# An attention and expert layer on one core: last schedule and last full tiles in another order, logits centred while the root forms, a third-order root step, and idle products on TensorE

## Chip, cores and metric

One core of a Trainium2 chip. The metric is the device time of the kernel in microseconds. The kernel is one instruction stream for each engine: TensorE (PE), VectorE (DVE), ScalarE (ACT), GpSimd (POOL) and SyncE (SP), which meet at semaphores.

## The reference

Two layers on x of 2 x 2048 tokens of 128 numbers. The first is an attention without softmax; the second sends each token to one of eight experts.

```python
x = x + attn(_layernorm(x), ...)
#   q, k l2-normalised per head (16 heads of 8), v = x @ w_v
#   resonance = 0.5 + 0.5 * tanh((q.k - 0.27) * 15)
#   fused = (resonance * gate_q * gate_k) @ v ; fused @ w_o + b_o
x = x + ffn(_layernorm(x), ...)
logits = t @ switch_w + switch_b
route_prob_max = max(softmax(logits)) ; routes = argmax(...)
y = gelu(t @ w1[e] + b1[e]) @ w2[e] + b2[e]      # e = routes, 8 experts, 128 -> 512 -> 128
out = y * route_prob_max
```

## The kernel before

The 4096 tokens are eight chunks of 512. A long loop of 683 units does the attention: in each unit TensorE makes three score tiles (`scores`, L1606), ScalarE turns them into three tiles of a ring with one sigmoid (`resonate`, L614), and TensorE multiplies them with the values into an accumulator (`values`, L1624) that VectorE takes at the end of each block (`take_block`, L949 and L951). Beside it, at fixed units (`at_unit`), TensorE does small jobs through one PSUM bank, `misc`: projecting and turning the next chunk, and for a finished chunk `wo`, `lnt` (turn the rows), `logits` and `rank`. VectorE works them off in one hand-written order.

Roots are formed on VectorE by `rsqrt`: an integer guess and then Newton steps, each operation linked to the next by a semaphore (`link`). There is a root for the factors of a chunk's layer norm, one on 128 elements a partition for the head norms (`inverse_norms`), and one on four elements in `offsets`, for the rows after attention.

`post_parts` holds the routing of a chunk: `residual`, `offsets` (root, row shift `mean_rs`, offset of the logits `lg_off`), `turned_rows`, `logits` (logits from PSUM, maximum, difference for the tanh, one-hot route), `shares` (softmax share from ScalarE's tanh, L620), and `ranks` (slot of each token). GpSimd then stores the rows of the chunk into a DRAM table sorted by expert (`store_rows`, L522 and L526). `schedule` decides, from the counts of tokens so far, which expert and which slots each of 39 tiles of 128 tokens has. Tiles 0 to 15 are worked off within the loop, in gaps of the engines (`loop_turn`, `loop_up`, `loop_gate`).

The rest stands after the loop. A tile is fetched by SP (`fetch`, L429), turned by TensorE (`turn_rows`, L1664), copied by VectorE (`take_turned`, L1388), multiplied up (`up`, L1680), given its gelu by ScalarE (`gelu_from_bank` L656, or `gelu_tile` L663 behind VectorE's bias, L1381), multiplied down (`down`, L1689), finished by VectorE (`finish_tile`, L1395 and L1118) and stored by GpSimd (L515). ScalarE copies the expert's weights into place (`stage_late`, L645 and L646). Tiles 16 to 20 (`IN_LOOP` to `FULL` - 1) are those that can be scheduled before the last chunk is routed; tiles 21 to 38 need the last schedule and the rows of the last chunk. In this stretch every engine follows an order written by hand; the diff shows the places.

## Time and profile before

| | |
|---|---|
| Time, median of 3 runs | 1056.17 us (1056.07 to 1056.96) |
| The profiled execution: its time | 1057.68 us |
| Its span, first to last instruction | 1055.9 us |
| ScalarE busy | 982.7 us, 93% |
| TensorE busy | 935.8 us, 89% |
| VectorE busy | 409.4 us, 39% |
| GpSimd busy | 101.5 us, 10% |
| Mean granted TensorE clock | 0.978 |

Busy shares are over the whole span. The loop ends at about 976 us of it; the last part, in which the engines take turns, reads differently, so the rows further down are taken by stretch.

### The profile page before, as it was taken

To read this page: it belongs to the slowest core of one execution; us is meant where nothing else is said; L and a number is where in the kernel's file an instruction comes from. 1 tells how busy PE (TensorE), PEld (TensorE's weight loads), DVE (VectorE), ACT (ScalarE), POOL (GpSimd) and SP (SyncE) were. 2 spreads that over 40 slices of the span, in tenths; PEclk is the share of its full clock that TensorE was granted. 3 is DMA by queue.
4 is the path that set the end of the run, shared out by engine and by line. 5 is a ranking of instruction groups with operands and counts; after the bars stand their busy time and mean duration, and the time that the engine had idled before them with its cause. 6 is when DMAs were issued, how large, how long until landed. Compare 5 with 4: busy or idle time off the path is not lost.

```text
span 1055.9 us, 19017 instructions
## 1 busy us (share of the span) xinstructions
PE 935.8 (89%) x7515; PEld 305.3 (29%) x7515; DVE 409.4 (39%) x1300; ACT 982.7 (93%) x809; POOL 101.5 (10%) x145
## 2 busy tenths in 40 slices
PE   3898999998899989998999988899999989999595
PEld 3222322222222212221222222133222322233595
DVE  7465354632244215330434213233422233232764
ACT  1899999899999999999999999999999999999574
POOL 2000000001000000100010000201021100311333
PEclk8899999899999999999999999999999999999888
DMA  5200000000000000000200000200000000900131
GB/s 131 63 2 2 1 1 2 1 1 21 2 6 17 1 1 1 21 1 1 85 22 1 2 1 1 61 9 16 8 27 7 4 4 1 251 22 7 41 86 28
DMA packets 30936, 25.29 MB, mean 24 GB/s; under 512 B 8169, under 2 KB 28270, under 8 KB 30848
## 3 DMA queue, kind: packets, MB, share of 16 engines
q1 hardware_dynamic: 27632, 17.62, 6.3%
q0 software_dynamic: 2784, 6.33, 1.8%
q8 instruction: 59, 0.97, 0.4%
q14 instruction: 29, 0.24, 0.1%
q10 hardware_dynamic: 432, 0.13, 0.0%
HBM read 12.33 MB, written 12.20 MB: 23 GB/s over the span
## 4 chain that ended last, share of the span: by engine, by line
ACT 38%; issue 28%; PE 27%; DVE 6%; POOL 0%; ACTq 0%; DVEq 0%; POOLq 0%
ACT ring L614 36%; PE psum L1624 13%; PE psum L1606 5%; PE psum L1680 2%; PE psum L1689 2%; PE psum L1438 1%; DVE ft L951 1%; ACT work L625 1%; PE psum L1580 0%; PE psum L1450 0%; PE psum L1476 0%; DVE work L756 0%; PE psum L1542 0%; PE psum L1570 0%; DVE nt_a L702 0%
## 5 line engine op out<-in xcount | busy, mean ns | idle before, releaser
L614 ACT ACTIVATE ring<-psum 128x1536 f32<-128x1536 f32 (+1 forms) x683 | 927.1, 1615 | 15.1 <-PE psum L1606 14.9
L1624 PE MATMUL psum<-ring,vw 128*32 128x512 f32 x4096 | 549.9, 609 | 21.9 <-DVE ft L951 16.6
L1606 PE MATMUL psum<-qm,kw 32*128 32x512 f16 x2048 | 268.6, 387 | 58.0 <-ACT ring L614 55.8
L1606 PEld LDWEIGHTS psum<-qm,kw 32*128 32x128 f16 x2048 | 66.4, 91 | 516.6 <-ACT ring L614 489.7
L1624 PEld LDWEIGHTS psum<-ring,vw 128*32 128x32 f32 x4096 | 81.9, 108 | 141.3 <-issue 129.7
L951 DVE SCALAR_TENSOR_TENSOR ft<-psum,own_rows,ft 128x512 f32<-128x512 f32 x40 | 30.0, 750 | 164.6 <-PE psum L1624 164.5
L515 POOL DMA_INDIRECT out_dram<-fo,fr x39 | 38.1, 977 | 288.3 <-DVE fo L1118 274.9
L522 POOL COPY rows<-tok_i 128x4 int32<-128x4 int32 x8 | 1.5, 193 | 637.7 <-DVE slot_i L1042 637.7
L1105 DVE COPY work<-psum 128x128 f32<-128x128 f32 x18 | 5.3, 292 | 83.5 <-PE psum L1574 83.4
L1125 DVE TENSOR_TENSOR work<-psum,work 128x512 f32<-128x512 f32 x16 | 11.1, 692 | 58.9 <-PE psum L1580 58.9
L526 POOL DMA_INDIRECT slot_rows<-rows,slot_i x32 | 31.9, 998 | 9.8 <-issue 7.3
L756 DVE SCALAR_TENSOR_TENSOR work<-psum,rs,qk_beta 128x256 f32<-128x256 f32 x32 | 13.9, 479 | 47.2 <-PE psum L1438 46.7
L1680 PE MATMUL psum<-work 128*128 128x128 f32 x184 | 29.0, 307 | 2.6 <-DVE work L1388 2.6
L1689 PE MATMUL psum<-work 128*128 128x128 f32 x184 | 26.3, 289 | 5.5 <-ACT work L656 5.0
L1680 PEld LDWEIGHTS psum<-work 128*128 128x128 f32 x184 | 24.9, 211 | 6.6 <-DVE work L1388 5.7
L1689 PEld LDWEIGHTS psum<-work 128*128 128x128 f32 x184 | 24.1, 205 | 5.9 <-ACT work L656 5.2
L828 DVE COPY kw<-psum 128x1024 f16<-128x1024 f16 x16 | 11.0, 691 | 33.6 <-PE psum L1476 33.4
L645 ACT ACTIVATE work<-kw 128x512 f32 x21 | 13.3, 632 | 9.2 <-DVEq L1410 5.1
L1438 PE MATMUL psum<-wqk_g,work 128*128 128x256 f32 x64 | 19.6, 436 | 1.4 <-ACT work L588 0.8
L663 ACT ACTIVATE work<-work 128x512 f32<-128x512 f32 x18 | 11.3, 629 | 10.0 <-DVE work L1381 10.0
L832 DVE COPY qm<-psum 128x1024 f16<-128x1024 f16 x14 | 9.7, 691 | 27.2 <-PE psum L1466 27.1
L1476 PE MATMUL psum<-ident,work 128*128 128x128 f16 x128 | 10.6, 232 | 9.8 <-DVE work L794 9.8
(199 smaller groups left out, 661.3 us busy)
## 6 DMA issues: line engine op xcount, KB each, us to landing
slot_rows<-pad_rows SPq DMA_DIRECT2D x8, 645.0 KB, 9.5
fr<-slot_rows SPq DMA_DIRECT2D x39, 129.0 KB, 2.1
xres<-in_L_attn_x_dram SPq DMA_DIRECT2D x8, 256.0 KB, 4.7
experts<-in_L_ffn_w_dram SPq DMA_DIRECT2D x8, 256.0 KB, 3.2
kw<-in_L_ffn_w_dram SPq DMA_DIRECT2D x8, 256.0 KB, 4.3
out_dram<-fo,fr POOLq DMA_INDIRECT x39, 2.3
experts<-in_L_ffn_b_dram SPq DMA_DIRECT2D x32, 0.5 KB, 2.5
experts<-in_L_ffn_b_dram SPq DMA_DIRECT2D x8, 64.0 KB, 3.1
```

The costliest lines, as they stand in the source:

```text
L515: pool.indirect_dma_start(out_tok[:, :], bass.IndirectOffsetOnAxis(ap=fr[:, r, TOKEN:RW].bitcast(I32), axis=0), fo[:, r % WORK_BUFS, :], None,
L526: pool.indirect_dma_start(slot_rows[:, :], bass.IndirectOffsetOnAxis(ap=slot_i[:, t:t + 1], axis=0), rows[:, t, :], None).then_inc(rows_st ...
L614: act.activation(ring[:, r0:r0 + n, :], psum[:, b0:b0 + n, :], ACT.Sigmoid, scale=SHARP / SPLIT ** 2, bias=-SHARP * THRESHOLD).then_inc(si ...
L645: act.activation(fw1[:, r, :], w1_all[:, bass.ds(e * F, F)], ACT.Copy)
L663: act.activation(fg[:, x % 2, :], fh[:, x % 2, :], ACT.Gelu_apprx_tanh).then_inc(gelu_ready, 1)
L756: last = dve.scalar_tensor_tensor(qk[:, :, tile, :], bank[:, t * 2 * D:(t + 1) * 2 * D].rearrange("p (a d) -> p a d", a=2), rs[:, 1, lo + ...
L951: dve.scalar_tensor_tensor(sums, acc, own_rows[:, g:g + 1], sums, ALU.mult, ALU.add).then_inc(acc_free, 1)
L1438: last = pe.matmul(bank[:, t * 2 * D:(t + 1) * 2 * D], turned_x[:, tile * P:(tile + 1) * P], wqk_g[:].rearrange("p a d -> p (a d)"), start ...
L1606: last = pe.matmul(psum[:, u % BUFS * UNIT + t % UNIT, :], kw[rows_j, at:at + P], qm[rows_j, s % Q_SLOTS, g, :], start=True, stop=True, ti ...
L1624: last = pe.matmul(acc[QR * j:QR * (j + 1), :], vw[:, at:at + QR], ring[:, slot_of[q * HG + j], :], start=(q in block_of), stop=(q + 1 in ...
L1680: last = pe.matmul(psum[:, 2 + x % 2, f * P:(f + 1) * P], fw1[:, x % WORK_BUFS, f * P:(f + 1) * P], ftt[:, x % 2, :], start=True, stop=True)
L1689: last = pe.matmul(psum[:, 4 + x % 2, 0:D], fg[:, x % 2, f * P:(f + 1) * P], fw2[:, x % WORK_BUFS, f, :], start=(f == 0), stop=(f == FC - 1))
```

## The change

Six edits, all without a new buffer or DMA:

- `rsqrt` does one Newton step of second order and one of third order (four operations) in place of three of second order. Its caller can hand it one operation to issue between the two.
- The logits are made as (raw - mean x column sum) x root + bias, so that `centre_logits` needs no root, and it frees the bank. In the last chunk it is issued between the two steps of the root; in all others it stands after `turned_rows`.
- `shares` writes the reciprocal of the sum directly, without the maximum of the exponentials (which is one).
- ScalarE no longer waits for the last schedule between tile 19's and tile 20's gelu: the stagings of tiles 21 and 22 stand behind the last full tile.
- VectorE copies tile 19's turned rows before the offsets; TensorE does `up(19)` ahead of the last `rank`. Ahead of `down(20)` TensorE does twenty products of the identity with itself into the accumulator bank, which nothing reads.
- `store_rows` copies the token numbers before it waits for the slots.

```diff
             def store_rows(c):
-                pool.wait_ge(row_ready, c + 1)
                 pool.tensor_copy(rows[:, :, TOKEN:RW]...).then_inc(tok_copied, 1)
                 pool.wait_ge(tok_copied, c + 1)
+                pool.wait_ge(row_ready, c + 1)
...
-            act.wait_ge(mean_ready, NCH)
+            act.wait_ge(mean_ready, 1)
...
             for x in range(IN_LOOP + 2, FULL):
                 gelu_from_bank(x)
-                if x + 2 == FULL:
-                    act.wait_ge(sched_ready, 3)
-                stage_late(x + 2)
+                if x + 2 < FULL:
+                    stage_late(x + 2)
+            act.wait_ge(sched_ready, 3)
+            stage_late(FULL)
+            stage_late(FULL + 1)
...
-                for _ in range(3):
-                    link(dve.scalar_tensor_tensor(t, y, -0.5, y, ALU.mult, ALU.mult))
-                    link(dve.tensor_tensor(u, t, a, ALU.mult))
-                    link(dve.scalar_tensor_tensor(y, u, 1.5, y, ALU.add, ALU.mult))
+                link(dve.scalar_tensor_tensor(t, y, -0.5, y, ALU.mult, ALU.mult))
+                link(dve.tensor_tensor(u, t, a, ALU.mult))
+                link(dve.scalar_tensor_tensor(y, u, 1.5, y, ALU.add, ALU.mult))
+                if between is not None:
+                    between()
+                link(dve.scalar_tensor_tensor(t, y, CUBIC, y, ALU.mult, ALU.mult))
+                link(dve.tensor_tensor(u, t, a, ALU.mult))
+                link(dve.scalar_tensor_tensor(t, u, -1.25 / CUBIC, u, ALU.add, ALU.mult))
+                link(dve.scalar_tensor_tensor(y, t, 1.875, y, ALU.add, ALU.mult))
...
+                def centre_logits():
+                    full("logits", c)
+                    dve.tensor_tensor(lg[:], misc[:, 0:TPC * E].rearrange("p (t e) -> p t e", e=E), lg_off[:],
+                                      ALU.subtract).then_inc(misc_free, 1)
...
-                    dve.tensor_scalar(mv[:, at, 0], mv[:, at, 0], 0.5, None, ALU.mult)
+                    link(dve.tensor_scalar(mv[:, at, 0], mv[:, at, 0], 0.5, None, ALU.mult))
+                    dve.tensor_tensor(lg_off[:], mv[:, at, 0:1].to_broadcast([P, TPC, E]),
+                                      sw_sum[:].unsqueeze(1).to_broadcast([P, TPC, E]), ALU.mult)
...
                 def logits():
-                    full("logits", c)
-                    dve.tensor_tensor(lg[:], misc[...], rs[...], ALU.mult).then_inc(misc_free, 1)
                     dve.wait_ge(misc_free, misc_no["logits", c] + 1)
-                    link(dve.tensor_tensor(lg[:], lg[:], lg_off[:], ALU.add))
+                    link(dve.tensor_tensor(lg[:], lg[:], rs[...], ALU.mult))
+                    link(dve.tensor_tensor(lg[:], lg[:], swb[...], ALU.add))
...
-                    dve.tensor_reduce(lmax[:], ex[:], AX.X, ALU.max)
-                    link(dve.reciprocal(esum[:], esum[:]))
-                    dve.tensor_tensor(rows[:, :, PROB:TOKEN], lmax[:].unsqueeze(2), esum[:].unsqueeze(2), ALU.mult)
+                    dve.reciprocal(rows[:, :, PROB], esum[:])
...
             residual()
             turned_rows()
             take_turned(IN_LOOP + 2)
-            offsets()
+            take_turned(IN_LOOP + 3)
+            offsets(centre_logits)
+            row_shifts()
             logits()
             shares()
             ranks()
-            take_turned(IN_LOOP + 3)
             finish_tile(IN_LOOP)
...
             down(IN_LOOP + 1)
+            up(IN_LOOP + 3)
             job("rank", NCH - 1)
-            up(IN_LOOP + 3)
             turn_rows(IN_LOOP + 4)
             for x in range(IN_LOOP + 2, FULL):
+                if x == FULL - 1:
+                    for _ in range(20):
+                        pe.matmul(acc[:, 0:P], ident[:], ident[:], start=True, stop=True)
                 down(x)
```

What stands in a row on VectorE when a chunk in the loop is routed, from the copy of the turned rows to the difference for the tanh (`lg`), before:

```order
L978 COPY tt<-psum 128x512
L998 TENSOR_TENSOR lg<-psum,rs 128x32
L1002 TENSOR_TENSOR lg<-lg,lg_off 128x32
L1003 TENSOR_REDUCE lmax<-lg 128x4
L1004 TENSOR_TENSOR cand<-lg,lmax 128x32
L1005 TENSOR_TENSOR lg<-lg,lmax 128x32
```

And now:

```order
L986 COPY tt<-psum 128x512
L991 TENSOR_TENSOR lg<-psum,lg_off 128x32
L1013 TENSOR_TENSOR lg<-lg,rs 128x32
L1016 TENSOR_TENSOR lg<-lg,swb 128x32
L1017 TENSOR_REDUCE lmax<-lg 128x4
L1018 TENSOR_TENSOR cand<-lg,lmax 128x32
L1019 TENSOR_TENSOR lg<-lg,lmax 128x32
```

Between the bank of logits and the last subtraction there were five operations and are six. The bias, which was in `lg_off`, is now an operation of its own behind the bank.

The same stretch on VectorE in the last chunk, after the loop, from the end of the root (`rs`) to the maximum, before:

```order
L704 SCALAR_TENSOR_TENSOR rs<-nt_b,rs 128x4
L986 SCALAR_TENSOR_TENSOR mean_rs<-mv,rs 128x4
L989 TENSOR_TENSOR lg_off<-mean_rs,sw_sum 128x32
L991 TENSOR_TENSOR lg_off<-lg_off,swb 128x32
L998 TENSOR_TENSOR lg<-psum,rs 128x32
L1002 TENSOR_TENSOR lg<-lg,lg_off 128x32
L1003 TENSOR_REDUCE lmax<-lg 128x4
```

And now, where the root's second step begins at L709:

```order
L706 SCALAR_TENSOR_TENSOR rs<-nt_b,rs 128x4
L991 TENSOR_TENSOR lg<-psum,lg_off 128x32
L709 SCALAR_TENSOR_TENSOR nt_a<-rs 128x4
L710 TENSOR_TENSOR nt_b<-nt_a,var_eps 128x4
L711 SCALAR_TENSOR_TENSOR nt_a<-nt_b 128x4
L712 SCALAR_TENSOR_TENSOR rs<-nt_a,rs 128x4
L1005 SCALAR_TENSOR_TENSOR mean_rs<-mv,rs 128x4
L1013 TENSOR_TENSOR lg<-lg,rs 128x32
L1016 TENSOR_TENSOR lg<-lg,swb 128x32
L1017 TENSOR_REDUCE lmax<-lg 128x4
```

Five operations from the root to the maximum have become three, and the centring stands within the root.

TensorE after the loop, from the logits of the last chunk (`sw,tt`) to the first products of tile 21, before (`work` are the tiles' operands: L1680 is `up`, L1689 is `down`, L1664 turns a tile's rows):

```order
L1553 MATMUL psum<-sw,tt 128x8 x4
L1680 MATMUL psum<-work 128x128 x4
L1689 MATMUL psum<-work 128x128 x4
L1559 MATMUL psum<-before,ones 128x40
L1561 MATMUL psum<-onehot,upper 128x32
L1680 MATMUL psum<-work 128x128 x4
L1664 MATMUL psum<-ident,fr 128x128
L1689 MATMUL psum<-work 128x128 x4
L1680 MATMUL psum<-work 128x128 x4
L1689 MATMUL psum<-work 128x128 x8
L1664 MATMUL psum<-ident,fr 128x128 x2
L1680 MATMUL psum<-work 128x128 x8
```

And now (L1698 is `up`, L1707 `down`, L1682 the turning, L1729 the idle products):

```order
L1698 MATMUL psum<-work 128x128 x4
L1707 MATMUL psum<-work 128x128 x4
L1698 MATMUL psum<-work 128x128 x4
L1577 MATMUL psum<-before,ones 128x40
L1579 MATMUL psum<-onehot,upper 128x32
L1682 MATMUL psum<-ident,fr 128x128
L1707 MATMUL psum<-work 128x128 x4
L1698 MATMUL psum<-work 128x128 x4
L1707 MATMUL psum<-work 128x128 x4
L1729 MATMUL psum<-ident 128x128 x20
L1707 MATMUL psum<-work 128x128 x4
L1682 MATMUL psum<-ident,fr 128x128 x2
```

Tile 19's `up` has moved ahead of the two rank products, and the twenty idle products separate tile 19's `down` from tile 20's.

## Rows read from the trace of the kernel before

**Rows 1.** Groups of the page: line, engine, busy time, mean, idle before
```profile
L614 ACT ACTIVATE ring<-psum 128x1536 f32<-128x1536 f32 (+1 forms) x683 | 927.1, 1615 | 15.1 <-PE psum L1606 14.9
```

**Rows 2.** Stretches: busy time of each engine (instructions), granted clock, DMA
```profile
985.00:992.00 7.00, 2.04 (x11) 1.71 (x10) 6.10 (x36) 2.83 (x9) 0.49 (x2) 0.75 0.00 0
1004.00:1009.00 5.00, 4.46 (x21) 4.05 (x20) 1.79 (x6) 1.03 (x2) 0.97 (x1) 0.50 0.44 119
1009.00:1046.00 37.00, 36.23 (x288) 33.22 (x287) 25.98 (x68) 30.29 (x49) 15.98 (x17) 1.00 0.22 60
```

**Rows 3.** Timeline of a chunk's routing in the loop (start, us, engine)
```profile
302.13 0.19 DVE L998 TENSOR_TENSOR lg<-psum,rs 128x32 f32<-128x32 f32 x1 [5.01 <-PE psum L1553]
...
303.03 0.19 DVE L1005 TENSOR_TENSOR lg<-lg,lmax 128x32 f32<-128x32 f32 x1
...
303.26 0.23 ACT L620 ACTIVATE tanh<-lg 128x32 f32<-128x32 f32 x1
```

**Rows 4.** ScalarE before that tanh, and the line of all tanhs
```profile
300.38 1.62 ACT L614 ACTIVATE ring<-psum 128x1536 f32<-128x1536 f32 x1
...
301.71 1.63 ACT L614 ACTIVATE ring<-psum 128x1536 f32<-128x1536 f32 x1
...
L620 ACT ACTIVATE tanh<-lg x8: 229/229/230, 244.0 to 987.1; 128x32 f32<-128x32 f32 x8
```

**Rows 5.** Timeline of the lead-in
```profile
17.39 0.29 DVE L702 SCALAR_TENSOR_TENSOR nt_a<-inv 128x128 f32<-128x128 f32 x1
...
20.32 1.23 DVE L782 TENSOR_TENSOR work<-work,inv 128x1024 f32<-128x1024 f32 x1
...
26.58 1.94 ACT L603 ACTIVATE qm<-psum 128x1024 f16<-128x1024 f16 x2 [2.31 <-PE psum L1466]
```

**Rows 6.** Timeline of TensorE in chunks 1 and 2
```profile
58.34 0.62 PE L1476 MATMUL psum<-ident,work 128*128 128x128 f16 x8 [0.92 <-DVE work L794]
...
98.66 1.06 PE L1624 MATMUL psum<-ring,vw 128*32 128x512 f32 x8 [2.09 <-DVE ft L951]
```

**Rows 7.** Timeline of VectorE after the loop
```profile
985.34 0.16 DVE L986 SCALAR_TENSOR_TENSOR mean_rs<-mv,rs 128x4 f32<-128x4 f32 x1
...
986.44 0.19 DVE L1003 TENSOR_REDUCE lmax<-lg 128x4 f32<-128x32 f32 x1
...
989.21 0.19 DVE L1029 TENSOR_REDUCE lmax<-ex 128x4 f32<-128x32 f32 x1
989.31 0.17 DVE L1030 RECIPROCAL esum<-esum 128x4 f32<-128x4 f32 x1
...
989.60 0.18 DVE L1035 TENSOR_TENSOR rank<-psum,run 128x32 f32<-128x32 f32 x1
...
990.65 0.17 DVE L1042 TENSOR_SCALAR slot_i<-slot_f 128x4 int32<-128x4 f32 x1
...
991.07 0.28 DVE L1395 TENSOR_TENSOR fo<-psum,work 128x128 f32<-128x128 f32 x1
...
993.53 0.29 DVE L1388 COPY work<-psum 128x128 f32<-128x128 f32 x1 [1.21 <-PE psum L1664]
993.74 0.41 DVE L1054 TENSOR_TENSOR grid<-run,iota_m 128x256 f32<-128x256 f32 x1
...
998.83 0.24 DVE L1082 TENSOR_SCALAR eid<-tile_e 128x18 int32<-128x18 f32 x1
```

**Rows 8.** Timeline of TensorE after the loop
```profile
1002.12 2.03 PE L1689 MATMUL psum<-work 128*128 128x128 f32 x8 [4.99 <-ACT work L656]
...
1005.12 3.78 PE L1680 MATMUL psum<-work 128*128 128x128 f32 x16 [0.55 <-DVE work L1388]
```

**Rows 9.** ScalarE and SP behind the schedule; the page's row of fetches
```profile
999.78 0.63 ACT L645 ACTIVATE work<-kw 128x512 f32 x1 [5.09 <-DVEq L1410]
...
999.88 36.57 SPq L429 DMA_DIRECT2D fr<-slot_rows  x18
...
fr<-slot_rows SPq DMA_DIRECT2D x39, 129.0 KB, 2.1
```

More of the change, by code:

```diff
@@ L24 @@
 RSQRT_SEED = 0x5F3759DF
+CUBIC = 0.375 ** 0.5
 UNIT = 3
@@ L996, in logits @@
                 def logits():
-                    full("logits", c)
-                    dve.tensor_tensor(lg[:], misc[:, 0:TPC * E].rearrange("p (t e) -> p t e", e=E),
-                                      rs[:, 0, OUT_ROWS:OUT_ROWS + TPC].unsqueeze(2).to_broadcast([P, TPC, E]),
-                                      ALU.mult).then_inc(misc_free, 1)
                     dve.wait_ge(misc_free, misc_no["logits", c] + 1)
-                    link(dve.tensor_tensor(lg[:], lg[:], lg_off[:], ALU.add))
+                    link(dve.tensor_tensor(lg[:], lg[:],
+                                           rs[:, 0, OUT_ROWS:OUT_ROWS + TPC].unsqueeze(2).to_broadcast([P, TPC, E]),
+                                           ALU.mult))
+                    link(dve.tensor_tensor(lg[:], lg[:], swb[:].unsqueeze(1).to_broadcast([P, TPC, E]), ALU.add))
                     link(dve.tensor_reduce(lmax[:], lg[:], AX.X, ALU.max))
@@ L1043, in ranks @@
                     dve.wait_ge(row_ready, c + 1)
-                return add_bias, residual, turned_rows, offsets, normal_rows, logits, shares, ranks
+                return add_bias, residual, turned_rows, centre_logits, offsets, row_shifts, normal_rows, logits, shares, ranks
             b3 = lambda ap, shape, at: ap.unsqueeze(at).to_broadcast(shape)
@@ L1214, in _ @@
             take_switch_sums()
-            add_bias, residual, turned_rows, offsets, normal_rows, logits, shares, ranks = post_parts(0)
+            add_bias, residual, turned_rows, centre_logits, offsets, row_shifts, normal_rows, logits, shares, ranks = post_parts(0)
             residual()
@@ L1220, in _ @@
             turned_rows()
+            centre_logits()
             logits()
@@ L1228, in _ @@
                 c, blocks = s + QC - 1, chunk_blocks[s]
-                add_bias, residual, turned_rows, offsets, normal_rows, logits, shares, ranks = post_parts(s - 1)
+                add_bias, residual, turned_rows, centre_logits, offsets, row_shifts, normal_rows, logits, shares, ranks = post_parts(s - 1)
                 residual()
@@ L1278, in _ @@
             s, blocks = QC + 1, chunk_blocks[QC + 1]
-            add_bias, residual, turned_rows, offsets, normal_rows, logits, shares, ranks = post_parts(s - 1)
+            add_bias, residual, turned_rows, centre_logits, offsets, row_shifts, normal_rows, logits, shares, ranks = post_parts(s - 1)
             residual()
@@ L1311, in _ @@
             s, blocks = QC + 2, chunk_blocks[QC + 2]
-            add_bias, residual, turned_rows, offsets, normal_rows, logits, shares, ranks = post_parts(s - 1)
+            add_bias, residual, turned_rows, centre_logits, offsets, row_shifts, normal_rows, logits, shares, ranks = post_parts(s - 1)
             residual()
@@ L1340, in _ @@
             s, blocks = QC + 3, chunk_blocks[QC + 3]
-            add_bias, residual, turned_rows, offsets, normal_rows, logits, shares, ranks = post_parts(s - 1)
+            add_bias, residual, turned_rows, centre_logits, offsets, row_shifts, normal_rows, logits, shares, ranks = post_parts(s - 1)
             residual()
@@ L1371, in _ @@
             assert IN_LOOP == 16
-            add_bias, residual, turned_rows, offsets, normal_rows, logits, shares, ranks = post_parts(NCH - 1)
+            add_bias, residual, turned_rows, centre_logits, offsets, row_shifts, normal_rows, logits, shares, ranks = post_parts(NCH - 1)
             add_bias()
```

16 lines of the change are left out of this document (9 added, 7 removed).

## The prediction

> **What bounds the kernel now.** I read the page first: ScalarE is busy for most of the span, and one line, the sigmoid that turns three banks of scores into ring tiles, takes almost all of it [rows 1]. So until the sigmoids end at about 976 us a change pays only where it removes or adds a wait of ScalarE. Then I read the stretches after that: TensorE's granted clock is 1.00 (2.4 GHz) in the steady run of last tiles from 1009 to 1046, but 0.75 in 985 to 992 and 0.50 (1.2 GHz) in 1004 to 1009, and in 985 to 992 the engine is busy for only 2.04 of 7 us [rows 2]. The timeline around one routing step in the loop shows who waits there, the timeline of the lead-in and the list of ScalarE's and TensorE's idle times show the early waits, and the timeline of 982 to 1010 us shows the hand-over that the schedule sits in.
>
> The reader should see four things. (a) Every chunk's tanh (L620) starts 0.03 us after the logits' last subtraction (L1005) ends: 303.03 + 0.19, then 303.26 [rows 3]. ScalarE is held by it: the sigmoid before starts at 301.71 and the tanh 1.55 us later, where back-to-back sigmoids start 1.33 us apart (301.71 less 300.38) [rows 4]. The printed time of the sigmoid is stretched over this wait, so no idle time is listed. I went through all seven in the loop (L620 runs eight times, the last one after it [rows 4]) and found the same 0.03 us at each. (b) The lead-in is one VectorE chain: nine root steps from 17.39 to 20.32, and behind them ScalarE's idle 2.31 us before the first queries [rows 5]. (c) TensorE waits 0.92 us for the keys of chunk 1, and 2.09 us for a block's accumulator in chunk 2 [rows 6]; both come right after a root on VectorE. (d) At the end VectorE makes the last schedule from 993.74 to 999.07, after 1.21 us of waiting for a turned tile [rows 7]. ScalarE stands 5.09 us at the schedule before it may do tile 20's gelu, so TensorE stands 4.99 us before that tile's second product, and starts again at half clock [rows 8, 9].
>
> **The change part by part.** *Third-order step.* A root had two plus nine linked steps, it now has two plus seven. On 128 elements a step is (20.32 - 17.39) / 9 = 0.326 us [rows 5], so 0.65 us less. In the lead-in the chain is unbroken: -0.65. The eight-tile root of the lead ends before a product that it waits for anyway: 0. Chunk 1: the wait of 0.92 falls to 0.27, -0.65. Chunk 2: VectorE gets to the block take 0.65 earlier, and the wait of 2.09 shrinks by that [rows 6]: -0.65. Later roots lie behind slack (TensorE's jobs come at fixed units). Together -1.95, between -0.65 and -2.3.
>
> *Centred logits in the loop.* Before, from the logits in PSUM: multiply, add, maximum, compare, subtract. Now the centring stands ahead of them, then multiply by the root, add the bias, maximum, and so on: one linked step more, as the order shows. Four such steps take 303.03 - 302.13 = 0.90 us [rows 3], 0.225 each. In the loop the root has long been done when the logits come, so "while the root forms" hides nothing there; the shorter offsets lie in VectorE's wait for the logits (5.01 us [rows 3]). ScalarE is already waiting, so 7 x 0.225 = +1.6 us. If the wait were taken up again by a late TensorE: +0.8. The 0.3 us that the shares lose lies behind the tanh: 0.
>
> *VectorE at the end.* To the slots (L1042, end 990.82): the turned tile moved ahead +0.21 (as from 993.53 to 993.74); root -2 x 0.20; the halved mean is now linked and an offset product stands in the way, +0.25; centring between two steps +0.11; the five steps from 985.34 to 986.44 become mean shift plus two, 0.53 for 1.10; the shares' last 0.39 (989.21 to 989.60) becomes 0.09 [rows 7]. Sum -0.70, slots at 990.1. Three of these are unlinked, and I count them at 0.08 to 0.11 (989.21 to 989.31 [rows 7]) where a linked one takes 0.20. The Trainium skill, in "VectorE: DVE Perf Modes", section "The DRAIN you can't avoid", says that leaving the semaphore out between chained operations saves nothing; by that these three would cost 0.3 us more. The trace disagrees by these rows, and I follow it. Then tiles 16 and 17 are finished in the same time as before (991.07 to about 992.3), the copy of tile 20 no longer waits 1.21, because TensorE now does tile 19's first product before the rank sums and turns tile 20 right after them: the schedule runs 991.6 to 996.95, 2.1 us earlier. The row stores on GpSimd start some 0.7 + 0.7 earlier too. So the first fetch goes 999.88 - 999.07 = 0.81 after it, at 997.8, and its rows are there 2.1 us later [rows 9], at 999.9; the second tile's at 1001.0.
>
> *ScalarE and TensorE at the end.* Finishing tile 16 (990.8) frees tile 18's second product and, 0.7 later, the staging of tile 20 (1.25 us); up(20) at 992.75, tile 20's gelu by 995 without the schedule's 5.09. TensorE has 18's and 19's second products and up(20), then twenty idle products of two passes each. At full clock a pass is 36.23 / 288 = 0.126 us [rows 2], the twenty 5.0 us; at half clock 3.78 / 16 = 0.236 [rows 8], 9.4 us. Before, the full hand-over was: down(20) ends 1004.15, up(21) starts 1005.12, that is 0.95 later [rows 8], and the half clock of the next two cost 1.15 more against full, so the comparable start is 1006.27.
>  - Clock full throughout: idle products 994.9 to 999.9, down(20) to 1001.0, up(21) at 1001.9. Gain 4.3.
>  - Clock half from the idle 986 to 991, as 0.75 in 985 to 992 says it is now, full again during the busy run: products before it end at about 996, idle ones at about 1001.5, down(20) 1002.5, up(21) 1003.5. Gain 2.8.
>  - Half for longer: up(21) at 1004.8, gain 1.5.
> I take 2.9, because the remaining idle (two of some 1.5 and 2.1 us with 0.8 us of work between) is like the one that cost the clock before. What is late next is the idle work itself: with none, down(20) could go at 997.7 when tile 18 is finished, and up(21) wait for the rows until 1001.2. So the idle products hide 5 us of waiting for the rows, and past 1001 they cost what they take. The tiles from 22 on keep 2.14 us each and the launch and the last stores stay.
>
> The Trainium skill, in "TensorE: Matmul & The Clock Gate", section "What's actually happening", says that the throttled clock is the default and that activity lifts it. That the 0.50 of 1004 to 1009 follows an idle 5 us agrees; a clock still low at 991 would make the first idle products slow, which is the second case above.
>
> **The sum.** -1.95 + 1.6 - 2.9 = -3.25 us. From the profiled execution (1057.68, span 1055.9, 1.8 around it) 1054.4; that execution is 1.5 above the median of the runs, so 1056.2 - 3.3 = 1052.9.
>
> **The rivals.**
> 1. *The forecast*, end gains 2 to 4 and the loop gives back about what the lead-in gains: 1051.3 to 1054.0. 0.62.
> 2. *The loop gives back nothing.* The tanh is late for another reason, or TensorE is the one behind, and 1.6 falls away, with the full clock at the end: -1.95 - 4.3 = -6.2, 1050.0. For it: TensorE is near its own limit in the loop. Against it: seven times 0.03 us. 0.14.
> 3. *Idle products in the way.* The clock stays at half and 9.4 us of them begin at 996.4: down(20) starts at 1005.8 instead of 1002.12, up(21) at 1008.7, 2.4 later than the comparable 1006.27. With +1.6 of the tanh and only the lead-in's 0.65 saved this is +3.4, 1059.6, slower. It decides when the idle products end later than about 1004.3. Against it: the engine is busy without a pause from 991, and before it was at 1.00 again by 1009 after some 7 us of work [rows 2]. 0.04.
> 4. *Same.* The early waits hide the shorter roots (0.65 instead of 1.95) and the end gives 1.5 to 2: -0.65 + 1.6 - 1.8 = -0.9, 1055.3. The waits at 58 and 98 us could turn into waits on something just behind. 0.20.
>
> **How the numbers follow.** 0.2%, or 2.1 us, is about what a measurement of this kernel tells from no change: faster means under 1054.1. Rivals 1 and 2 are faster, so 0.76 with the rounding of their edge; rival 4 and the rim of 1 are the same, 0.19; slower 0.05. The likeliest case gives 1052.9. For 8 in 10 the range runs from case 2 with some of it left out to case 4: 1050.3 to 1055.3.
>
> **What the changed profile would show.** Right: first sigmoid 0.65 earlier; the wait near 58 us about 0.3; logits to tanh 1.36 instead of 1.13 in each chunk, still 0.03 behind the subtraction; the schedule ending 6.8 us after the slots instead of 8.25; no wait of ScalarE at the schedule before tile 20's gelu; clock at or near 1.00 from the idle products on. Wrong: ScalarE's sigmoids in the loop no longer than before in total (2); idle products at 0.236 us a pass to their end (3); up(21) waiting for rows and not for idle products; another stretch at half clock opening or closing within the loop as the start moves (the mean of 0.978 says that there are some), which would shift the result by 1 to 2 us either way and which I can't foresee.

## The result and the profile after

The changed kernel takes 1052.2 us (median of 7 runs, 1050.63 to 1052.91); the kernel before, measured beside it, 1056.17 (median of 7 runs, 1054.52 to 1060.73). The two medians are 3.97 us apart. The ratio taken over all of these runs is 0.9953, 95% interval 0.9935 to 0.9971: faster by 0.29 to 0.65%, or about 5 us. Its profiled execution took 1052.64 us, 5.04 below that of before, with a span of 1050.7 and a mean clock of 0.984.

I cut each profile at the start of the last ring sigmoid. It starts at 973.10 us here and at 974.46 before, so 1.36 us of the gain lie ahead of it. From there to the end of the span it is 77.62 us, and was 81.40: 3.78 us lie behind it. The line of the sigmoids on the page, as in [rows 1], hardly differs:

```profile
L615 ACT ACTIVATE ring<-psum 128x1536 f32<-128x1536 f32 (+1 forms) x683 | 926.7, 1616 | 13.9 <-PE psum L1624 13.7
```

**The lead-in and the first chunks**, as in [rows 5, 6]:

```profile
17.66 0.29 DVE L704 SCALAR_TENSOR_TENSOR nt_a<-inv 128x128 f32<-128x128 f32 x1
...
19.94 1.22 DVE L790 TENSOR_TENSOR work<-work,inv 128x1024 f32<-128x1024 f32 x1
...
26.20 1.94 ACT L604 ACTIVATE qm<-psum 128x1024 f16<-128x1024 f16 x2 [2.31 <-PE psum L1484]
```

```profile
56.66 0.62 PE L1494 MATMUL psum<-ident,work 128*128 128x128 f16 x8 [0.41 <-DVE work L802]
...
96.33 1.07 PE L1642 MATMUL psum<-ring,vw 128*32 128x512 f32 x8 [1.44 <-DVE ft L959]
```

The root's steps now run from 17.66 to 19.94: seven of 0.326, two fewer, but the chain began 0.27 later in this execution, so ScalarE has its queries 0.38 earlier. TensorE's wait for the keys of chunk 1 fell from 0.92 to 0.41, that for the accumulator in chunk 2 from 2.09 to 1.44, which is two steps exactly.

**A chunk's routing**, the same as in [rows 3]:

```profile
299.26 0.19 DVE L991 TENSOR_TENSOR lg<-psum,lg_off 128x32 f32<-128x32 f32 x1 [5.01 <-PE psum L1571]
...
300.38 0.19 DVE L1019 TENSOR_TENSOR lg<-lg,lmax 128x32 f32<-128x32 f32 x1
...
300.61 0.23 ACT L621 ACTIVATE tanh<-lg 128x32 f32<-128x32 f32 x1
```

From the logits in PSUM to the tanh it is 1.35 us (300.61 less 299.26) and was 1.13 (303.26 less 302.13). The tanh still follows the last subtraction by 0.04 (in [rows 3] too it is 303.26 less 303.22). From the start of the sigmoid ahead of a tanh to the tanh itself it would be 1.33 us without a wait; summed over the seven tanhs of the loop, the time above that went from 2.35 to 3.94 us: 1.59 given back.

**VectorE at the end**, as in [rows 7]:

```profile
984.11 0.16 DVE L1005 SCALAR_TENSOR_TENSOR mean_rs<-mv,rs 128x4 f32<-128x4 f32 x1
...
984.64 0.19 DVE L1017 TENSOR_REDUCE lmax<-lg 128x4 f32<-128x32 f32 x1
...
988.54 0.17 DVE L1054 TENSOR_SCALAR slot_i<-slot_f 128x4 int32<-128x4 f32 x1
988.75 0.29 DVE L1412 TENSOR_TENSOR fo<-psum,work 128x128 f32<-128x128 f32 x1
...
990.13 0.42 DVE L1066 TENSOR_TENSOR grid<-run,iota_m 128x256 f32<-128x256 f32 x1
...
995.34 0.25 DVE L1094 TENSOR_SCALAR eid<-tile_e 128x18 int32<-128x18 f32 x1
```

Against the last sigmoid the slots end at 15.61 us and were at 16.36, 0.75 earlier. The schedule starts 1.42 us behind them where it was 2.92, since the 1.21 us of waiting for a turned tile are gone and the copy of tile 19 stands further ahead. It ends at 22.49 where it was 24.61: 2.12 earlier.

**TensorE, ScalarE and SP at the end**, as in [rows 8, 9], and the stretches as in [rows 2]:

```profile
989.57 1.57 PE L1707 MATMUL psum<-work 128*128 128x128 f32 x8 [2.29 <-DVE fo L1130]
991.45 2.05 PE L1698 MATMUL psum<-work 128*128 128x128 f32 x8 [0.31 <-issue]
...
994.29 4.63 PE L1729 MATMUL psum<-ident 128*128 128x128 f32 x40
998.76 1.06 PE L1707 MATMUL psum<-work 128*128 128x128 f32 x8
...
1000.13 0.33 PE L1682 MATMUL psum<-ident,fr 128*128 128x128 f32 x1 [0.21 <-DMA fr<-slot_rows]
1000.79 2.05 PE L1698 MATMUL psum<-work 128*128 128x128 f32 x16 [0.33 <-DVE work L1405]
...
1003.39 1.16 PE L1707 MATMUL psum<-work 128*128 128x128 f32 x8 [0.44 <-ACT work L664]
1004.80 1.13 PE L1698 MATMUL psum<-work 128*128 128x128 f32 x8 [0.25 <-issue]
```

```profile
993.53 1.14 ACT L657 ACTIVATE work<-psum,work 128x128 f32<-128x128 f32 x4 [1.15 <-PE psum L1698]
996.31 0.63 ACT L646 ACTIVATE work<-kw 128x512 f32 x1 [1.63 <-DVEq L1428]
```

```profile
996.64 4.77 SPq L430 DMA_DIRECT2D fr<-slot_rows  x5
```

```profile
984.00:991.00 7.00, 3.12 (x22) 2.60 (x20) 6.24 (x33) 3.69 (x11) 1.38 (x3) 0.94 0.00 1
991.00:996.00 5.00, 4.69 (x33) 4.58 (x33) 4.27 (x21) 2.52 (x9) 3.78 (x5) 0.75 0.32 109
996.00:1001.00 5.00, 4.47 (x38) 4.04 (x37) 2.04 (x8) 2.41 (x4) 2.80 (x3) 1.00 0.48 134
```

ScalarE does tile 20's gelu at 993.53 without asking for the schedule. The forty passes of the idle products take 4.63 us, 0.116 each: the clock was full again by then. The first products of tiles 21 and 22 (`up`, sixteen in a row) take 2.05 us where they took 3.78 at half clock. Two small waits are new behind them: 0.44 for the first gelu and 0.25 ahead of `up(23)`, which needs a staging of ScalarE (L647, 1003.98).

`up(23)` is a good landmark, because from it on everything keeps its pace: it starts 31.70 us behind the last sigmoid (before: 35.49), and from it to the end of the span it is 45.9 us in both.

### The profile page after: what moved, and what is told of

It is laid out like the page before. It is cut to its first block, busy times and chain, and to the rows that moved or that the text cites. A ratio compares the mean times of both kernels' runs of the same rounds, so it can differ in the third digit from the quotient of the medians.

```text
span 1050.7 us, 19038 instructions
## 1 busy us (share of the span) xinstructions
PE 936.1 (89%) x7555; PEld 306.6 (29%) x7555; DVE 397.1 (38%) x1233; ACT 982.6 (94%) x809; POOL 101.2 (10%) x145
## 4 chain that ended last, share of the span: by engine, by line
ACT 37%; PE 30%; issue 25%; DVE 6%; POOL 0%; ACTq 0%; DVEq 0%; POOLq 0%
ACT ring L615 35%; PE psum L1642 15%; PE psum L1624 6%; PE psum L1698 2%; PE psum L1707 2%; PE psum L1456 1%; DVE ft L959 1%; ACT work L626 1%; PE psum L1571 1%; PE psum L1729 0%; PE psum L1598 0%; PE psum L1468 0%; PE psum L1494 0%; DVE work L764 0%; PE psum L1560 0%
## 5 line engine op out<-in xcount | busy, mean ns | idle before, releaser
L615 ACT ACTIVATE ring<-psum 128x1536 f32<-128x1536 f32 (+1 forms) x683 | 926.7, 1616 | 13.9 <-PE psum L1624 13.7
L1707 PE MATMUL psum<-work 128*128 128x128 f32 x184 | 25.1, 280 | 3.3 <-DVE fo L1130 2.3
L1698 PE MATMUL psum<-work 128*128 128x128 f32 x184 | 27.0, 292 | 0.9 <-issue 0.6
L1698 PEld LDWEIGHTS psum<-work 128*128 128x128 f32 x184 | 23.0, 197 | 4.9 <-DVE work L1405 3.1
L1707 PEld LDWEIGHTS psum<-work 128*128 128x128 f32 x184 | 22.9, 195 | 3.9 <-issue 2.4
L1588 PE MATMUL psum<-work 128*128 128x128 f32 x128 | 18.5, 288 | 0.0
L1598 PE MATMUL psum<-work 128*128 128x128 f32 x128 | 18.5, 288 | 0.0
```

The costliest lines, as they stand in the source:

```text
L615: act.activation(ring[:, r0:r0 + n, :], psum[:, b0:b0 + n, :], ACT.Sigmoid, scale=SHARP / SPLIT ** 2, bias=-SHARP * THRESHOLD).then_inc(si ...
L1588: last = pe.matmul(misc[:, P:P + D], fg[:, x % 2, f * P:(f + 1) * P], fw2[:, (x - 2) % WORK_BUFS, f, :], start=(f == 0), stop=(f == FC - 1))
L1598: last = pe.matmul(misc[:, f * P:(f + 1) * P], fw1[:, x % WORK_BUFS, f * P:(f + 1) * P], ftt[:, x % 2, :], start=True, stop=True)
L1698: last = pe.matmul(psum[:, 2 + x % 2, f * P:(f + 1) * P], fw1[:, x % WORK_BUFS, f * P:(f + 1) * P], ftt[:, x % 2, :], start=True, stop=True)
L1707: last = pe.matmul(psum[:, 4 + x % 2, 0:D], fg[:, x % 2, f * P:(f + 1) * P], fw2[:, x % WORK_BUFS, f, :], start=(f == 0), stop=(f == FC - 1))
```

## The experiments

One profiled execution says little of the loop. The landmarks of all runs, in us:

```
kernel           median  ratio [95%]             first  last   schedule up(21) up(23) end
                                                 sigm.  sigm.  --- behind the last sigmoid ---
before           1056.17 1                       28.41  974.46 24.61  30.66  35.49  81.40
changed          1052.20 0.9953 [0.9935,0.9971]  28.02  973.10 22.49  27.69  31.70  77.62
a1_no_idle       1052.69 0.9959 [0.9943,0.9976]  27.54  970.95 22.50  27.30  31.97  77.88
d1_old_act       1052.19 0.9963 [0.9949,0.9976]  27.81  971.38 22.48  27.84  31.75  77.65
a2_three_steps   1054.91 0.9981 [0.9965,0.9997]  28.36  974.59 23.00  28.09  32.02  77.92
b3_forty_idle    1057.19 0.9993 [0.9979,1.0008]  28.01  974.31 22.49  32.97  36.99  82.90
a3_loop_logits   1051.00 0.9938 [0.9918,0.9957]  28.01  972.94 22.49  28.04  32.06  77.97
a4_tanh_later    1051.29 0.9935 [0.9916,0.9954]  27.99  971.57 22.50  27.91  31.93  77.83
b4_both          1050.52 0.9918 [0.9892,0.9944]  28.01  970.65 22.48  28.42  32.48  78.39
c1_takes         1048.43 0.9928 [0.9910,0.9945]  28.00  968.74 22.48  27.89  31.91  77.79
b1_gelu_first    1055.87 0.9981 [0.9965,0.9997]  27.95  974.75 24.62  30.52  35.35  81.26
b2_root_only     1053.82 0.9963 [0.9947,0.9979]  27.98  971.51 24.21  29.90  35.02  80.85
d2_order_only    1057.23 1.0012 [0.9999,1.0024]  28.66  973.15 23.52  29.62  34.89  80.70
e1_end_only      1056.15 0.9990 [0.9978,1.0003]  28.67  976.23 22.87  28.98  34.48  80.33
```

Ratios are against runs of the kernel before on the same chip, whose median was 1056.07 to 1057.57, so ratios compare better than the times. The kernel before, b1 and d2 have one and the same loop, and e1's, with two small edits on VectorE, has the same waits in it; yet their last sigmoid stands at 973.15 to 976.23. Stretches of half clock in the loop make most of the difference, and they come at other places from one execution to the next. Here is ScalarE near 190 us, before and then in d2, and the stretch of 186 to 197 us of both (granted clock 0.69 and 1.00):

```profile
188.69 1.45 ACT L614 ACTIVATE ring<-psum 128x1536 f32<-128x1536 f32 x1 [0.88 <-PE psum L1606]
192.89 4.28 ACT L614 ACTIVATE ring<-psum 128x1536 f32<-128x1536 f32 x3 [2.74 <-PE psum L1606]
```

```profile
188.96 1.45 ACT L614 ACTIVATE ring<-psum 128x1536 f32<-128x1536 f32 x1 [0.88 <-PE psum L1606]
192.05 5.48 ACT L614 ACTIVATE ring<-psum 128x1536 f32<-128x1536 f32 x4 [1.65 <-PE psum L1606]
```

```profile
186.00:197.00 11.00, 9.29 (x55) 2.11 (x55) 10.28 (x24) 7.12 (x6) 0.00 (x0) 0.69 0.00 1
186.00:197.00 11.00, 8.58 (x71) 2.38 (x69) 10.05 (x23) 8.25 (x7) 0.00 (x0) 1.00 0.00 1
```

The same wait is 1.09 us longer where the clock is 0.69 than where it is 1.00. So I read the loop by the distances from each sigmoid to the next: what an edit does shows there at the same place and with the same size in every run that has it, and what the clock does comes and goes.

The end has such a spread too. The changed kernel, a3, a4, b4 and c1 have the same instructions behind the loop, and their schedules end within 0.02 us of each other (22.48 to 22.50), but the stretch to the end is 77.62 to 78.39. In b4, the longest, the product ahead of the idle ones still ran at half clock. A difference below 0.8 us in the last column therefore doesn't tell what an edit did.

**What ends the hand-over.** Three runs on the changed kernel, two on the kernel before, and one with a part of the change. First, the idle products left out, and with twenty more:

```diff
-                if x == FULL - 1:
-                    for _ in range(20):
-                        pe.matmul(acc[:, 0:P], ident[:], ident[:], start=True, stop=True)
```

> The changed kernel without the twenty idle products. Theory (the idle products fill a wait for the rows and keep TensorE's clock at full): down(20) runs as soon as tile 18 is finished, some 2 us earlier, but turning tile 22 still waits for its rows, so up(21) starts at most 0.4 us earlier than with them; TensorE is idle for about 2 us before down(20) and 2 more behind it, the granted clock falls to 0.50, and the first two tiles of the tail take about 1.2 us more. Span against the changed kernel: +0.5 to +1.5 us. Rival (the idle products are in the way, the clock would have stayed): -0.3 to -1 us.

> The changed kernel with forty idle products in place of twenty. Theory: twenty of them take 5.0 us at full clock less what they still hide; in the changed kernel's trace they end at about 998.9 and the second rows come at about 1000.1, with down(20) and two turnings in between, so nothing is left to hide: +4.6 to +5.1 us. Rival (the rows or the staging set the hand-over, and idle products have slack): under +4 us.

Without them, TensorE's timeline:

```profile
994.49 1.62 PE L1707 MATMUL psum<-work 128*128 128x128 f32 x8 [2.09 <-DVE fo L1130]
...
997.99 0.47 PE L1682 MATMUL psum<-ident,fr 128*128 128x128 f32 x1 [0.79 <-DMA fr<-slot_rows]
998.25 3.62 PE L1698 MATMUL psum<-work 128*128 128x128 f32 x16
```

`up(21)` waits for the rows of tile 22 and then runs at half clock (0.50 in 995 to 1000), 3.62 us instead of 2.05; but it starts 0.39 earlier against the last sigmoid and nothing waits behind it, and the stretch to the end is only 0.26 longer. Less than the 0.5 to 1.5 expected, and within the spread above: that the twenty products gain anything in the changed kernel is not shown. With forty idle products:

```profile
996.20 9.21 PE L1729 MATMUL psum<-ident 128*128 128x128 f32 x80
...
1007.28 2.05 PE L1698 MATMUL psum<-work 128*128 128x128 f32 x16 [0.75 <-DVE work L1405]
```

`up(21)` comes 5.28 later and so does the end: 20 products more cost their 4.6 us in full and some more, also more than the 4.6 to 5.1 expected. With twenty, the turn of tile 22 still waited 0.21 us for its rows; in b4, where they ended later, no product waits for rows any more, so there is no room for more than twenty.

Second, ScalarE's order: put back in the changed kernel (d1), and alone in the kernel before (b1).

```diff
             for x in range(IN_LOOP + 2, FULL):
                 gelu_from_bank(x)
+                if x + 2 == FULL:
+                    act.wait_ge(sched_ready, 3)
-                if x + 2 < FULL:
-                    stage_late(x + 2)
-            act.wait_ge(sched_ready, 3)
-            stage_late(FULL)
-            stage_late(FULL + 1)
+                stage_late(x + 2)
```

> The changed kernel with ScalarE's order of before at the end: the staging of tile 21, which waits for the schedule, stands again ahead of the gelu of tile 20. If the reorder on ScalarE is worth as little here as it was alone in the kernel before (about 0.1 us), up(21) starts within 0.3 us of where it does in the changed kernel (27.69 us behind the loop's last sigmoid) and the time is the same within 0.3 us, because the idle products end only at 998.9 us and the rows of tile 22 arrive at 1000.1. Rival: with the schedule earlier the gelu of tile 20 is now what binds: finish of tile 20 and with it down(20) come about 1 to 1.5 us later and so does the end, 1 us or more slower than the changed kernel.

> The kernel before with ScalarE's order alone changed: tile 20's gelu stands ahead of the wait for the last schedule, the stagings of tiles 21 and 22 behind it. Theory: down(20) then waits only until tile 18 is finished behind the schedule, and runs at about 1000 instead of 1002.1 us of the trace; up(21) waits for the rows and starts at about 1003.4 instead of 1005.1: -1.7 us at half clock, -2.8 us if the clock is full there. Rival (the earlier schedule and rows, by VectorE's and TensorE's order, make the gain at the end and this edit only moves the wait): 0 to -0.7 us.

In b1 the reorder removed the wait for the gelu, and another took its place, as the rival had it:

```profile
1000.41 1.23 PE L1691 MATMUL psum<-work 128*128 128x128 f32 x8 [3.55 <-DVE fo L1120]
1004.41 0.78 PE L1666 MATMUL psum<-ident,fr 128*128 128x128 f32 x2 [2.76 <-DMA fr<-slot_rows]
1005.27 3.40 PE L1682 MATMUL psum<-work 128*128 128x128 f32 x16
```

Against the last sigmoid `down(20)` goes 2.0 us earlier (25.66 for 27.66), and then TensorE waits 2.76 for the rows: the end moves by 0.14. The times came out 0.19% lower (0.03 to 0.35), 2.0 us and more than this trace shows; its loop is that of before, and where the rest would come from stays open. In d1 the gelu again waits for the schedule and ends late, but the idle products cover it:

```profile
992.72 4.63 PE L1727 MATMUL psum<-ident 128*128 128x128 f32 x40
997.19 1.06 PE L1705 MATMUL psum<-work 128*128 128x128 f32 x8
...
999.22 2.05 PE L1696 MATMUL psum<-work 128*128 128x128 f32 x16 [0.38 <-DVE work L1403]
```

The end is 0.03 us from the changed kernel's. By the traces the reorder, as a single edit on either kernel, made 0.14 us or less, which is within the spread.

Third, the order of VectorE and TensorE alone in the kernel before (d2), and then all of the schedule's part, with neither ScalarE's order, nor the idle products, nor the new root, nor the new logits in the loop (e1).

```diff
             take_turned(IN_LOOP + 2)
+            take_turned(IN_LOOP + 3)
             offsets()
...
-            take_turned(IN_LOOP + 3)
             finish_tile(IN_LOOP)
...
+            up(IN_LOOP + 3)
             job("rank", NCH - 1)
-            up(IN_LOOP + 3)
```

> The kernel before with one edit: VectorE turns tile 19 ahead of offsets() instead of behind ranks(), and TensorE does up(19) ahead of the rank product. Roots, centring, ScalarE's order and products as before. If the order on those two engines carries the gain at the end, the schedule ends 1.2 to 1.4 us earlier against the last sigmoid of the loop (24.61 us behind it before, now about 23.3), the way from that sigmoid to the first product of up(21) shrinks from 30.66 to 29.3 or so, and the time is 1.0 to 1.5 us below before (ratio about 0.9988). Rival: the earlier schedule is worth nothing without the shorter centring and roots, since VectorE's turn of tile 19 moves as much work ahead of the root as it takes from behind it: schedule within 0.3 us of 24.61 and no gain in time.

> The schedule's part of the change alone: VectorE's and TensorE's order at the end (as in the run of the order alone, where the stretch from the loop's last sigmoid to the end was 80.7 us against 81.4), and in the last chunk the centring inside the root, the row shifts behind it and the reciprocal straight into the rows. Roots of three second-order steps everywhere, logits of chunks 1 to 7 in the old form, ScalarE's order of before, no idle products. If the shorter chain to the schedule is what the end gained by, the schedule ends about 23.0 us behind the last sigmoid (before 24.61, order alone 23.52, changed kernel 22.49), up(21) starts about 28 us behind it, the stretch from that sigmoid to the end is 78.2 to 78.8 us, and with a loop as before the time is 2.6 to 3.2 us below before (ratio 0.9970 to 0.9976). Rival: the parts gain only together with the idle products or ScalarE's order: the schedule is earlier by the same, but the stretch stays near 80.7 us and the time within 1 us of before.

In d2 the schedule came 1.09 us earlier (1.2 to 1.4 were expected) and the end only 0.70; in the times there is no gain (ratio 1.0012). In e1 the schedule came 1.74 us earlier, as expected, and the end only 1.07, to 80.33: nearer the rival's 80.7 than the 78.2 to 78.8 of the theory. Its TensorE, and its stretch of 1005 to 1010 us:

```profile
1002.17 2.07 PE L1722 MATMUL psum<-work 128*128 128x128 f32 x8 [4.15 <-ACT work L657]
...
1005.21 3.78 PE L1713 MATMUL psum<-work 128*128 128x128 f32 x16 [0.45 <-DVE work L1420]
...
1009.00 1.91 PE L1722 MATMUL psum<-work 128*128 128x128 f32 x8
```

```profile
1005.00:1010.00 5.00, 4.79 (x22) 4.79 (x23) 1.93 (x5) 1.94 (x4) 0.97 (x1) 0.50 0.40 114
```

TensorE stands 4.15 us at the gelu that ScalarE holds behind the schedule, and from then everything up to 1010.8 runs at half clock: `down(20)` 2.07 us instead of 1.06, the two first products 3.78 instead of 2.05, `down(21)` 1.91 instead of 1.16. In d1 (idle products, old ScalarE order) all of these run at full clock, and in a1 (no idle products, new order) the last of them does. The four corners, as stretches behind the last sigmoid: with both 77.62, without the idle products 77.88, without the reorder 77.65, without either 80.33. The last corner also has the root of before, worth 0.30 at the end by a2 and 0.55 by b2; so 79.8 to 80.0, a sum and not a run. **With the schedule early, either of the two edits alone removes 1.9 to 2.4 us; what the second adds to it, at most 0.3 here, is less than the spread of this stretch.**

**The roots.** Three second-order steps in the changed kernel (a2), and the new step alone in the kernel before (b2).

```diff
-                link(dve.scalar_tensor_tensor(t, y, CUBIC, y, ALU.mult, ALU.mult))
-                link(dve.tensor_tensor(u, t, a, ALU.mult))
-                link(dve.scalar_tensor_tensor(t, u, -1.25 / CUBIC, u, ALU.add, ALU.mult))
-                link(dve.scalar_tensor_tensor(y, t, 1.875, y, ALU.add, ALU.mult))
+                for _ in range(2):
+                    link(dve.scalar_tensor_tensor(t, y, -0.5, y, ALU.mult, ALU.mult))
+                    link(dve.tensor_tensor(u, t, a, ALU.mult))
+                    link(dve.scalar_tensor_tensor(y, u, 1.5, y, ALU.add, ALU.mult))
```

> The changed kernel with three second-order root steps again. Theory as the two traces now read (roots on the path in the lead-in and in chunks 1 to 4): the first sigmoid 0.4 to 0.65 us later, the last sigmoid of the loop about 3 us later than in the changed kernel, and the end 0.3 later: +3.4 us. Rival (the prediction's terms, three places only): +1.95 in the loop, +2.3 in all. Second rival: the earlier gain in chunks 1 to 4 came from another phase of the clock and not from the root: +0.65 to +1 us.

> The kernel before with the third-order root step alone. Theory: the loop's end comes 3.1 us earlier (lead-in, chunks 1 to 4), the last schedule another 0.4 us: -3.5 us. Rival (the three places of the prediction): -1.95 - 0.4 = -2.3 us.

The root alone takes 0.37% off (0.21 to 0.53%), 3.9 us or 2.2 to 5.6; putting the old one back costs 0.28%, about 3 us, against the changed kernel. These intervals hold the theory and the rival alike. The distances between the sigmoids decide it: before near 61 us, and changed:

```profile
61.20 1.45 ACT L614 ACTIVATE ring<-psum 128x1536 f32<-128x1536 f32 x1 [0.20 <-PE psum L1606]
63.61 2.79 ACT L614 ACTIVATE ring<-psum 128x1536 f32<-128x1536 f32 x2 [0.96 <-PE psum L1606]
```

```profile
61.93 4.13 ACT L615 ACTIVATE ring<-psum 128x1536 f32<-128x1536 f32 x3 [0.76 <-PE psum L1624]
```

The five kernels with three steps (before, b1, d2, e1, a2) and the nine with the new one differ at five places, and the sizes agree to 0.02 us: 0.16, 0.34 and 0.15 near 55, 61 and 64 us (chunk 1), 0.65 near 100 (chunk 2; e1 has a half-clock stretch on top there), 0.16 near 147. That is 1.46 in the loop. The first sigmoid is at 28.41 in the mean of the five and at 27.93 in the mean of the nine, 0.48 earlier. So the root is worth 1.9 us up to the last sigmoid, and with the 0.30 to 0.55 behind it 2.2 to 2.5 in all: the rivals with the prediction's three places (2.3) came out, and the theories of 3.4 and 3.5 didn't. What b2's last sigmoid is earlier beyond that lies at places near 36, 338 and 534 us where the clock differs between the two executions. Near 36 us, behind the lead-in, the waits are 1.6 to 2.7 us in the five and 0.95 to 2.7 in the nine; whether a shorter root makes the small ones likelier stays open.

**The logits in the loop, and the tanh.** The logits of chunks 1 to 7 in the old form (a3), the tanh one sigmoid later (a4), and both (b4).

```diff
                 def centre_logits():
+                    if c < NCH - 1:
+                        return
...
-ROUTES_AFTER = 3
+ROUTES_AFTER = 4
```

> The changed kernel with the old logits (multiply, add) in the seven chunks of the loop, and the centred ones in the last chunk alone. Theory (ScalarE's tanh waits for the last subtraction in every chunk): seven times 0.22 us less between the sigmoids, the last sigmoid 1.6 us earlier, -1.6 us in all. Rival (ScalarE is held by TensorE anyway, and the tanh's wait replaces another one): 0 to -0.5 us.

> The changed kernel with the tanh of each chunk of the loop one unit (one sigmoid, 1.33 us) later in ScalarE's order. Theory (ScalarE stands at the tanh): the waits before the seven tanhs in the changed kernel's trace, 0.41 to 0.89 us each, 3.9 us in sum, all vanish: -3.9 us. Rival (VectorE's shares and the block take behind them come later by the same time, so TensorE waits for the accumulator instead): 0 to -1.5 us, with TensorE's waits for the block take grown.

> The changed kernel with the old logits in the loop and the tanh one unit later. Theory: with the tanh a unit later no wait is left before it, so the shorter chain to it is worth nothing more: the same as the kernel with the later tanh alone, -3.9 us against the changed kernel. Rival (the two add up, because VectorE's chain also holds the block takes): -4.5 to -5.5 us.

In a3 the way to the tanh is back at 1.12 us, and the wait ahead of the seven tanhs back at 2.29 in sum (changed: 3.94):

```profile
298.93 0.19 DVE L1023 TENSOR_TENSOR lg<-psum,rs 128x32 f32<-128x32 f32 x1 [5.01 <-PE psum L1588]
...
300.05 0.23 ACT L621 ACTIVATE tanh<-lg 128x32 f32<-128x32 f32 x1
```

That is the 1.6 us of the theory, at seven places; the last sigmoid is only 0.16 earlier, since this execution has a half-clock stretch at 506 to 509.4 us that costs 1.5. In a4 ScalarE no longer waits for any of the seven tanhs, 3.94 us less; but two sigmoids at 422.8 and 771.3 us are newly late by 0.51 and 0.63, that at 682.17 by 0.44 where it was 0.21, behind blocks that VectorE takes, and smaller ones bring what comes back to about 2.1 us. The theory of -3.9 was wrong, and what is left, 1.8, is near the rival's 1.5. The times say 0.15 to 0.18% less than the changed kernel for each, inside the intervals. For both together the ratio is 0.9918, 3.7 us below the changed kernel and inside a4's interval, so whether the two add up isn't told.

**A candidate.** b4, with two of VectorE's block takes earlier in chunk 4 (c1).

```diff
-            squares(QC)
+            dve.wait_ge(misc_free, misc_no["qk1", QC] + 1)
+            link(dve.tensor_tensor(qkn.rearrange("p a t d -> p (a t d)"), qk_flat, qk_flat, ALU.mult))
             take_blocks(1)
+            sum_squares()
...
                 turned_rows()
+                if s == QC:
+                    take_block(blocks[0])
                 centre_logits()
```

> The changed kernel with three edits: the logits of chunks 1 to 7 in the old form (centring behind the root), tanh one sigmoid later in each chunk (both as in the run with both edits, which came out at 0.9918 of before), and new: in chunk 4 VectorE takes a block between the square and the sum of the key norms, and one ahead of that chunk's logits instead of behind them. If ScalarE's stalls near 186 to 197 us and 531 us come from blocks that VectorE takes late there, about 2 to 3.5 us of stall leaves the loop and the time is 1047 to 1049 us. Rival: these stalls belong to TensorE's half-clock stretches and only move when the blocks are taken elsewhere: the loop's last sigmoid stays within 0.5 us of 970.65 and the time near 1050.5 us.

TensorE waiting for the accumulator in b4, then in c1, and the stretch of 186 to 197 us of both:

```profile
187.34 1.93 PE L1659 MATMUL psum<-ring,vw 128*32 128x512 f32 x8 [1.71 <-DVE ft L959]
```

```profile
187.76 1.06 PE L1662 MATMUL psum<-ring,vw 128*32 128x512 f32 x8 [0.45 <-DVE ft L959]
```

```profile
186.00:197.00 11.00, 8.70 (x63) 1.72 (x64) 7.64 (x20) 8.27 (x8) 0.00 (x0) 0.84 0.00 1
```

```profile
186.00:197.00 11.00, 9.25 (x84) 2.99 (x88) 9.58 (x22) 9.73 (x9) 0.00 (x0) 1.00 0.00 1
```

The wait fell from 1.71 to 0.45 us, no half clock follows it, and ScalarE's stall there went from 2.85 to 0.51. In d2 and b3, which don't have this edit, the stall there is 1.77 and no half clock follows either, so 1.1 of the 2.34 may be the clock and not the edit. Near 530 us the tanh of chunk 4 now comes 1.06 late, since a block take stands ahead of its logits, in place of a stall of 0.85. The last sigmoid is 1.9 earlier than in b4, past the 0.5 that the rival allowed. The time of 1048.43 us is in the range expected and the shortest measured: its runs (1046.82 to 1049.62) all lie below those of the changed kernel (1050.63 to 1052.91). Against b4 the ratios (0.9928 and 0.9918) tell no difference. So versions beyond the changed kernel exist, but that c1 beats b4 was not shown.

## Why the prediction was right, and where it was off

The sign, the range and the two mechanisms (the loop gives back at the tanh, the end gains by an earlier schedule and a fuller clock) came out. The time was 0.7 us below the one named, and that is in part luck: in the profiles it was 5.04 for 3.25, since the end gave 0.9 more than forecast and half clock in the loop about 1.0 more.

- **Centring in the loop, +1.6.** Measured 1.59, at seven places, and gone in a3. Right. But the remark that the sigmoid's printed time is stretched over the wait is wrong: in [rows 4] the sigmoid before a wait has 1.63 us and the one with no wait behind it 1.62. The printed times of neighbours overlap by 0.3 us, and that hides the wait. So the sign for rival 2, sigmoids no longer in total than before, came (926.7 us for 927.1) although the 1.59 us were lost: this total can't show such a wait.
- **VectorE's slots -0.70, schedule 2.1 earlier.** Measured 0.75 and 2.12; the schedule ended 6.88 us behind the slots for 6.8. Right, with the cheap unlinked operations: the root's second step starts at 983.33, 0.10 behind the unlinked centring at 983.23.
- **End, -2.9: mis-sized, measured -3.78.** The case "clock full throughout" came nearest: it put `up(21)` at 1001.9 of the old trace, 27.44 us behind the last sigmoid, and it stands at 27.69. I had taken the value near the case of half clock, which has the idle products end at about 1001.5; they ended at 998.92, or 1000.28 with the loop's 1.36 added. The clock was half only from 990.1 to 993.5, ahead of the idle products, and these took 0.116 us a pass where I had 0.126. The full case was priced at -4.3; of the missing 0.5, 0.25 lies in `up(21)` and the rest behind it, where two waits stand (0.44 and 0.25) that I had not seen: at full clock TensorE overtakes the first gelu and ScalarE's staging. (`up(21)` started 0.97 behind the end of `down(20)` before, not 0.95.)
- **Why the end gains** was told as one chain. The runs show that the earlier schedule alone gives 1.07 us (e1), and that the rest needs either the reorder or the idle products, not both. The idle products do stand where TensorE would wait, but the waits are 2.09, 0.62 and 0.79 us in a1 and not the forecast's 5, and without the products the end is 0.26 later, within the spread.
- **Rows of tile 22.** Expected 4.05 us behind the schedule, they let the turn begin at 4.54 (1000.13 less 995.59), the first fetch at 1.05 instead of 0.81. A sign of being wrong showed with it: the turn of tile 22 waits 0.21 us for its rows, behind the idle products.
- **Roots, -1.95.** By all fourteen profiles 1.94: first sigmoid -0.48, chunk 1 -0.65, chunk 2 -0.65, and -0.16 near 147 us. The sum is right, its parts less so: the lead-in was put at -0.65, and the place near 147 stood among those with slack. In this pair of profiles the first sigmoid is 0.39 earlier, and chunk 1's 0.65 is in three waits, of which TensorE's for the keys is 0.51.
- **The loop in all, -0.35 forecast, -1.36 in this pair.** The missing 1.0 is half clock in other places: 0.60 near 36 us and 0.64 near 196, less 0.16 near 536. At 196 it isn't the root: a1, d1 and b2, which have it too, keep 0.5 to 0.7 us there that this profile lost. The prediction named such stretches as worth 1 to 2 us either way.
- **Rivals.** Rival 2 had the full clock but no loss at the tanh; the first came in the main, the second did not. Rival 3 needed idle products at half clock, and no run shows that; b3 shows the other half of it, idle products in the way, at full clock: 5.3 us for twenty too many. Rival 4 did not come.

## What to carry to other kernels

Before adding up two edits that both fill or remove one idle stretch of an engine, ask which of them still has work when the other is there: here either of two edits gave the same 2 us or so. An operation added to a small chain costs its full time wherever another engine already waits at the chain's end. Moving the consumer by a slot removes that wait, but what hangs on the chain behind it can take half of it back (a4: 3.94 us less, about 2.1 more elsewhere). Where equal code ends a stretch up to 3 us apart, don't compare two spans: list the distances between equal instructions of a long loop in several runs. What the edit does stands at the same places in all of them.

## What the runs showed of the hardware

- A 128x128 product of the identity (f32) took 0.116 us a pass at full clock (4.63 / 40 and 9.21 / 80) and real products 0.236 at half (3.78 / 16). In b3 they kept the clock at 0.98 (996 to 1005 us) and TensorE from its work for as long.
- A half-clock stretch outlasts the idle time that it comes with: in e1 TensorE stood idle for 4.15 us up to 1002.17, and the clock was half from 1000.5 to 1010.8; in a1, behind an idle piece of 2.09 us and around two of 0.62 and 0.79, from 995.0 to 1001.8.
- The same code with the same waits gets such a stretch in one execution and not in another: near 190 us the granted clock over 11 us was 0.69 in the kernel before and 1.00 in d2, behind the same wait of 1.71 us of TensorE.
- Half clock costs ScalarE too, though its sigmoids don't depend on it: they wait for scores. At that place it stood 2.74 us in the kernel before and 1.65 in d2.
